# Delta stage of an eight-core decoder kernel: the order of a pass, with the last chunk's scores in its first half and the values turned one pass later

**Trace summary.** The page is one execution under the profiler, slowest core; times in us unless marked ns, Lnnn a source line. Parts: engine busy times, 40 slices in busy tenths (PEclk is TensorE's granted clock), DMA queues, the critical chain, the costliest instruction groups (busy, mean ns, idle before and its releaser), DMA issues. The chain is left out here.

```text
span 2318.0 us, 41177 instructions; the slowest of 8 cores (2291.5 to 2318.0 us)
## 1 busy us (share of the span) xinstructions
PE 1873.6 (81%) x11948; PEld 1002.1 (43%) x11956; DVE 1218.1 (53%) x2521; ACT 819.0 (35%) x1630; POOL 886.9 (38%) x2238
## 2 busy tenths in 40 slices
PE   6999978888376646579989898898898988976775
PEld 2444434433233324345445454554544545443452
DVE  0554456677466653346555565555555556543235
ACT  1111136666467753223333333333333333321111
POOL 1101101111267740555545565555555555540000
PEclk9999979988789978789899999999999999976887
DMA  7000042000000001021111212212112021112800
GB/s 209 19 19 0 0 136 83 28 28 24 18 1 1 1 1 58 22 49 40 43 39 35 51 34 49 49 25 51 35 47 51 22 51 42 27 22 73 258 1 9
DMA packets 147977, 101.36 MB, mean 44 GB/s; under 512 B 113200, under 2 KB 122544, under 8 KB 146480
## 3 DMA queue, kind: packets, MB, share of 16 engines
q1 hardware_dynamic: 146032, 89.03, 14.3%
q10 hardware_dynamic: 1728, 9.71, 1.5%
HBM read 89.27 MB, written 8.91 MB: 42 GB/s over the span
## 5 line engine op out<-in xcount | busy, mean ns | idle before, releaser
L1389 PE MATMUL bank<-da_x_t,da_weights 128*128 128x512 f32 x1024 | 543.9, 658 | 3.7 <-DVE da_conv_q L1950 2.5
L1804 POOL TENSOR_TENSOR da_blocks_inv<-da_blocks_inv,da_outer_product 128x60 f32<-128x60 f32 (+24 forms) x992 | 285.4, 288 | 142.8 <-POOL da_outer_product L1801 0.9
L1389 PEld LDWEIGHTS bank<-da_x_t,da_weights 128*128 128x128 f32 x1024 | 186.6, 202 | 172.0 <-issue 153.7
L1929 DVE SCALAR_TENSOR_TENSOR da_rhs<-bank,da_scales,da_v_tok 128x128 f32<-128x128 f32 x224 | 78.7, 351 | 279.7 <-PE bank L1469 279.7
L1801 POOL TENSOR_TENSOR da_outer_product<-da_blocks_inv,x_tok 128x60 f32<-128x60 f32 (+24 forms) x496 | 137.4, 277 | 193.6 <-DMA x_tok<-da_grams 120.4
L1801 POOL TENSOR_TENSOR da_outer_product<-da_blocks_inv,da_blocks_in 128x60 f32<-128x60 f32 (+24 forms) x496 | 137.3, 277 | 162.7 <-DMA da_blocks_in<-da_grams 90.1
L1872 DVE SCALAR_TENSOR_TENSOR da_k_lin<-bank,da_taps,da_k_lin 128x511 f32<-128x511 f32 (+2 forms) x192 | 143.7, 749 | 34.6 <-ACT da_k_lin L1640 16.6
L1872 DVE SCALAR_TENSOR_TENSOR da_v_lin<-bank,da_taps,da_v_lin 128x511 f32<-128x511 f32 (+2 forms) x192 | 143.5, 747 | 20.0 <-ACT da_v_lin L1640 2.7
L1469 PE MATMUL bank<-da_state,da_k_feat 128*64 128x128 f32 x896 | 103.7, 309 | 46.7 <-DVE da_state L1922 33.6
L1922 DVE SCALAR_TENSOR_TENSOR da_state<-da_state,da_decay_end,bank 128x128 f32<-128x128 f32 x384 | 114.9, 341 | 30.3 <-PE bank L1463 30.2
L851 PE MATMUL bank<-w_tern,tf_xq_t 128*128 128x352 bf16 x512 | 92.3, 334 | 31.8 <-DVE tf_h L1030 31.6
(11 more groups left out here) (330 smaller groups left out, 3348.2 us busy)
## 6 DMA issues: line engine op xcount, KB each, us to landing
da_weights<-qkvz_dram SPq DMA_DIRECT2D x16, 768.0 KB, 4.4
da_blocks_in<-da_grams SPq DMA_DIRECT2D x64, 128.0 KB, 2.7
x_tok<-da_grams SPq DMA_DIRECT2D x64, 128.0 KB, 2.7
raw<-gate_t_dram ACTq DMA_DIRECT2D x4, 1408.0 KB, 15.4
la_x_t<-x_t_dram SPq DMA_DIRECT2D x4, 1024.0 KB, 10.2
x_tok<-x_dram SPq DMA_DIRECT2D x1, 4096.0 KB, 31.2
xa_ctx_tok<-ctx_dram SPq DMA_DIRECT2D x16, 256.0 KB, 2.9
xa_ctx_t<-ctx_tiles_dram SPq DMA_DIRECT2D x16, 256.0 KB, 2.6
```

The costliest lines, as they stand in the source:

```text
L1389: mm = pe.matmul(project_bank[s][:, :], weights[h % 2][:, SLOT[which], c, :], x_t[:, c, S * bp + s, :], start=c == 0, stop=c == KT - 1)
L1804: pool.tensor_tensor(inverse[:, at:ROWS, 0:m], inverse[:, at:ROWS, 0:m], product, ALU.subtract) \
```

**Starting point.**

| What | Value |
|---|---|
| Profiled execution, device time | 2319.65 us |
| Its span on the slowest core | 2318.0 us (cores 2291.5 to 2318.0) |
| Granted TensorE clock of that core | 0.901 of 2.4 GHz |
| Busy share TensorE / VectorE / ScalarE / GpSimd, whole span | 81% / 53% / 35% / 38% |
| TensorE busy and clock, 1500 to 1570 us | 63.82 of 70 us, 0.95 |
| Mean of one: conv tap L1872 (DVE), state L1922 (DVE), rhs L1929 (DVE), tap L1640 (ACT) | 749, 341, 351, 688 ns |
| The three taps of the queries L1950 (DVE), one call every second pass | 1.65 us |

**Task.**

```python
mixed = silu(causal_conv4(x @ W_qkv))           # q, k, v: [B, T, H, 128], H = 16, T = 512
q, k = l2norm(q) * 128 ** -0.5, l2norm(k)
def step(S, inp):                                # S: [B, H, 128, 128]
    q_t, k_t, v_t, g_t, b_t = inp
    S = S * exp(g_t)
    delta = (v_t - k_t @ S) * b_t
    S = S + outer(k_t, delta)
    return S, q_t @ S
o = l2_normed(scan(step) * silu(x @ W_z)) @ W_out
```

**Modification.** On TensorE the transposes of a pair's values (`turn_v`) leave the end of the pass in which they are made and stand between the key projections of the next pass, the pass that scans them. All four key projections come ahead of the first recall; `own_scores` and `own_inner` (the last chunk's scores) move from the last third of the pass to its first half and middle; the value projections move up; both `invert_keys` stand together. ScalarE and VectorE follow: `turned_v` to the head of the pass, both key `conv_taps` one place earlier, `seen_scores` and `inner_scores` earlier. `own_inner` gets a wait for `dve_double` "both". No operation is added or removed.

```diff
--- before.py
+++ after.py
@@ -1480,6 +1480,7 @@
 
                 def own_inner(i):
                     pe.wait_ge(*dve_own.now(i, "scores"))
+                    pe.wait_ge(*dve_double.now(i, "both"))
                     for s in range(S):
                         mm = pe.matmul(inner[unit(s), :], t_low[i % 2][unit(s), LAST, :], seen_own[unit(s), :], start=True, stop=True)
                     mm.then_inc(*pe_own.step("inner"))
@@ -1539,36 +1540,42 @@
                             step(r, c)
 
                     keys(0, 0)
+                    if has(r):
+                        turn_v(r, 0)
+                    keys(0, 1)
+                    if has(r):
+                        turn_v(r, 1)
+                    keys(1, 0)
                     scan(grow, 0)
-                    keys(0, 1)
+                    keys(1, 1)
                     scan(recall, 1)
                     if it == 0:
                         decay_sums()
                     if has(n):
                         turn_k(n, 0)
-                    keys(1, 0)
+                        own_scores(n)
                     scan(grow, 1)
-                    keys(1, 1)
-                    scan(recall, 2)
                     if has(n):
                         turn_k(n, 1)
                         double_left(n)
+                    scan(recall, 2)
+                    values(0, 0)
                     scan(grow, 2)
-                    values(0, 0)
                     if has(n):
                         double_both(n)
                     values(0, 1)
                     scan(recall, 3)
                     if has(a):
                         grams_of(a)
+                    if has(n):
+                        own_inner(n)
                     scan(grow, 3)
                     values(1, 0)
                     scan(recall, 4)
+                    values(1, 1)
+                    scan(grow, 4)
                     if has(n):
                         invert_keys(n, 0)
-                    scan(grow, 4)
-                    values(1, 1)
-                    if has(n):
                         invert_keys(n, 1)
                     scan(recall, 5)
                     if has(a):
@@ -1577,15 +1584,8 @@
                         else:
                             own_gates(a // 2)
                     scan(grow, 5)
-                    if has(n):
-                        own_scores(n)
-                        turn_v(n, 0)
                     scan(recall, 6)
-                    if has(n):
-                        turn_v(n, 1)
                     scan(grow, 6)
-                    if has(n):
-                        own_inner(n)
                     scan(recall, LAST)
                     if has(a) and a % 2 == 1:
                         norms(a // 2)
@@ -1717,8 +1717,12 @@
                 act.wait_ge(*dve_pre.now(0, "beta_rest"))
                 for it in range(PAIRS + SCANNED):
                     a, n, r = it, it - SOLVED, it - SCANNED
+                    if has(r):
+                        turned_v(r, 0)
                     if has(a):
                         tap(a, 0, K, k_lin, act_key, pe_key)
+                    if has(r):
+                        turned_v(r, 1)
                     if has(n):
                         turned_k(n, 0)
                     if has(a):
@@ -1732,15 +1736,12 @@
                     if has(n):
                         tap(n, 0, V, v_lin, act_value, pe_value)
                         silu_v(n, 0)
+                        tap(n, 1, V, v_lin, act_value, pe_value)
                         inverted_keys(n, 0)
-                        tap(n, 1, V, v_lin, act_value, pe_value)
                         inverted_keys(n, 1)
                         silu_v(n, 1)
                     if has(a) and a % 2 == 0:
                         tap_q(a // 2)
-                    if has(n):
-                        turned_v(n, 0)
-                        turned_v(n, 1)
                     if has(a):
                         if a % 2 == 0:
                             silu_q(a // 2)
@@ -1967,14 +1968,16 @@
 
                     if has(n):
                         turned_right(n)
+                    if has(a):
+                        conv_taps(a, 0, K, k_lin, act_key, dve_key)
                     scan(carry, 0)
                     scan(remain, 1)
                     if has(a):
-                        conv_taps(a, 0, K, k_lin, act_key, dve_key)
+                        conv_taps(a, 1, K, k_lin, act_key, dve_key)
                     scan(carry, 1)
+                    if has(n):
+                        seen_scores(n)
                     scan(remain, 2)
-                    if has(a):
-                        conv_taps(a, 1, K, k_lin, act_key, dve_key)
                     scan(carry, 2)
                     if has(n):
                         doubled(n)
@@ -1986,19 +1989,17 @@
                     if has(a):
                         scaled_gram(a)
                     scan(carry, 4)
-                    scan(remain, 5)
                     if has(n):
                         conv_taps(n, 1, V, v_lin, act_value, dve_value)
+                    scan(remain, 5)
                     scan(carry, 5)
+                    if has(n):
+                        inner_scores(n)
                     scan(remain, 6)
                     if has(a) and a % 2 == 0:
                         taps_q(a // 2)
-                    if has(n):
-                        seen_scores(n)
                     scan(carry, 6)
                     scan(remain, LAST)
-                    if has(n):
-                        inner_scores(n)
                     if has(a) and a % 2 == 1:
                         query_norms(a // 2)
                     if has(r):
```

**Forecast.** TensorE was taken to bound the delta stage, busy nine tenths of it. Net new waits of 3.2 us a pass, 93 us over 29 passes, plus 30 us for slow projections gave 2460 us as likeliest, range 2395 to 2525.

**Outcome.** Slower: a run takes 6.2% more time than it did.

The changed kernel takes 2473.69 us (median of 4 runs) against 2336.48 us before. The ratio is 1.0615, 95% interval 1.0505 to 1.0725: slower, inside the predicted range and 14 us above the predicted time. The profiled execution has a span of 2468.7 us on its slowest core and a granted TensorE clock of 0.868 there, against 0.901.

A forecast was written before the change was run, and what follows sets the result against it.

The forecast's parts named there:

- a wait of 3.4 us at recall 2: Front of the pass: a 6.3 us chain to the state, about 2.9 us of other TensorE work meanwhile, 3.4 us idle.
- The end of the pass, bare of filler: Grow 5 to the outputs without filler: 4.7 us holding 1.9 us of matmuls, 2.9 us idle in the mean.
- Conv taps ahead of rhs 5: Where conv taps precede rhs 5 on VectorE, about 0.4 us is added.
- Three old waits: End of the pass: waits of 34.0, 21.4 and 15.8 us go, 71.2 us in all, 2.6 us in each of 27 passes.
- New waits less old ones: Whole pass: 6.7 us new against 2.6 gone and some 0.9 replaced, 3.2 us a pass, 93 us over 29 passes.
- 30 us were added for more projections at the lower clock: Projections after idle stretches: 3.78 us instead of 1.98 at the lower clock, 30 us added for more of them.

**Why the prediction was right.**

The main cause of the slowdown is one place on VectorE: the conv taps of the second unit's keys stand ahead of the state that recall 2 on TensorE needs (the second read of the carried state in a pass), and their input comes late because ScalarE has an eviction and a silu before it. With that one VectorE call moved back behind rhs 2, the operation that follows recall 2, the kernel took 1.0042 times the time before, and not 1.0615: 133 of 142 us, in a comparison in which the kernel before took 2316.53 us. With the taps left there and only ScalarE's tap put ahead of the eviction and the silu it took 1.0135 times, so it needs both orders together.

- *The front of the pass would gain a wait of 3.4 us at recall 2.* It is 3.17 us. The chain of transpose, eviction, silu, tap, conv taps and state is what the trace after shows, and taking its ScalarE part out cut the wait to 1.20 us.
- *The end of the pass, bare of filler, would take 4.7 us from grow 5 (TensorE's part of the sixth update of the state) to the outputs, 2.9 idle in the mean.* It took 5.61 us in a pass without the conv taps of the queries (1538.60 to 1544.21 us in the trace after) and 5.88 in one with them (1579.52 to 1585.40), and idled 2.32 and 3.45 us, 2.9 in the mean; some of its matmuls ran at the lower clock. In the kernel with the key taps moved back the same end of a pass took 4.90 us; putting the values' transposes back there as well left it at 4.90 and made the kernel 34 us faster.
- *Conv taps ahead of rhs 5 would add 0.4 us.* The wait at grow 5, which reads rhs 5, is 0.2 us.
- *Three old waits, 71.2 us in 27 passes or 2.6 us a pass, would come off: for the silu of the values before their transposes, for p_t before the outputs and for the last chunk's scores.* By name they did: none of the three was left after. As a gain the term holds only because the idle time of the new end was booked against it; by itself it overstates. With the scores moved alone, two of these waits, 37.2 us, went and the kernel gained 17 us, because the links of the scan (state and rhs) came to end the waits instead, a little later. Moving the transposes, which had 34.0 us of wait before them, cost 34 us.
- *New waits less old ones would come to 93 us.* 28 passes show 3.06 us more idle time a pass, 89 us in 29 passes. The term was right within 5 us.
- *30 us were added for more projections at the lower clock.* This is the term that was mis-sized: the same TensorE instructions took 1.69 us longer a pass, 49 us in 29 passes, 19 us more than forecast. In the kernel before the first projection of a pass was slow in 20 of 28 passes; after, it is slow in all 28, and the one behind the wait at recall 2 is slow too (3.49 us for 1.98). The 30 us were a guess, worked out from no count of slow projections. These 19 us, less the 4 by which the waits were put too high, come to about the 14 us by which the time came out above the forecast.

The Trainium skill, TensorE: Matmul & The Clock Gate, Part 1, says that the array's clock is gated between two rates, 1.2 and 2.4 GHz, by how busy the engine has lately been. The traces here agree with the two rates: the same projection takes 1.98 or up to 3.78 us, at a granted clock of 1.0 or 0.5. The same page's section "Why this matters for your kernels" advises against long idle gaps between bursts of matmuls. The projection behind the gap of 3.17 us was slow in all 28 passes, which fits that, and so does the clock that came back in all 28 when the gap was cut to 1.20 us. Short gaps in a row did it too: with the wait at recall 2 gone, no gap at the end of the two passes read was longer than 1.59 us, and yet the first projection of the next pass took 3.25 to 3.78 us in each of fourteen passes between 1213 and 1690 us. There the measurement decides.

**What to carry to other kernels.**

When several engines execute in program order, a call moved earlier on one of them is only as early as its latest input on the others: follow the moved call's input through every engine's list before counting what the move frees. A wait that stands before a link of a serial chain is worth only what the chain is shorter without it, and work that fills the chain's gaps is free there and costs its full length where TensorE has no gap. Price new idle time on TensorE twice, once as waiting and once as the slower clock behind it: here the second was 36% of the loss (1.69 of 4.75 us a pass). And take such a figure from the whole stage: the first projection of a pass was slow in some passes of the kernel before and not in others, so two passes can mislead.

**What the runs showed of the hardware.**

The clock's share was not expected to be so large, and it does not follow the amount of waiting. With the key taps moved back, the kernel waits 98.9 us in 28 passes, 3.5 a pass, no more than the kernel before (98.3 in 27, 3.6 a pass), and is still 0.4% slower: from 1085 to 2050 us its granted clock is 0.92 against 0.95 before. With the scores alone moved, at 3.4 us of waits a pass, it is 0.96. The first projection of a pass is slow in 28 of 28 passes, 20 of 28 and 14 of 28. That the waits lie together at the end of the pass does not tell the three apart: of the 7 us before the outputs TensorE idles 3.3, 3.1 and 3.1 us in the mean. With the key taps and the values' transposes both put back it idles least, 2.3 us a pass and 2.1 of those 7 us, and still 27 of 28 first projections are slow. These are the groups of TensorE that waited in the first of these kernels, the one with the key taps moved back, 1010 to 2050 us:

```profile
L1469 PE MATMUL bank<-da_state,da_k_feat 128*64 128x128 f32 x796 | 89.2, 299 | 64.7 <-DVE da_state L1923 64.2
L1463 PE MATMUL bank<-da_rhs,da_keys_inv 64*128 64x128 f32 x680 | 83.6, 320 | 22.3 <-DVE da_rhs L1930 22.3
...
L1495 PE MATMUL bank<-da_rhs,da_p_t 64*64 64x128 f32 x112 | 17.7, 401 | 11.9 <-DVE da_rhs L1930 10.0 <-issue 1.5
```

That equal waiting can come with a different granted clock is shown by these runs; what decides it stays open.
